# Centred output projections that feed the norms, a split 8-wide self-attention, two units for the left-over rows, and another opening

## The chip, the cores and the metric

The kernel runs on the 8 cores of one Trainium2 chip at once. Each core computes one batch row, with the same program and its own inputs; the cores don't talk to each other. The metric is the device time of the slowest core in microseconds (us). Before the change it was 336.35 us, the median of 3 runs (332.32, 336.35 and 336.51).

## What is computed

A stack of four attention layers on x (8 x 100 x 128) with a context (8 x 1444 x 96), in float32. Cut to what matters (`mha(q, kv, heads)` is softmax attention with its input projections, `ln` a layer norm over the 128 features):

```python
x = x + mha8(x, ctx) @ Wo + bo                          # layer 0, 16 heads of 8
h = x                                                    # layer 1, 16 heads of 64
h = h + mha64(ln(h), ln(h)) @ wo1 + bo1
h = h + mha64(ln(h), ctx) @ wo2 + bo2
lin, gate = split(ln(h) @ w_ff1 + b_ff1)
x = h + lin * gelu(gate) @ w_ff2 + b_ff2
x = ln(x + mha8(x, x) @ w_so + b_so)                     # layer 2, 16 heads of 8
x = ln(x + mha8(x, ctx) @ w_co + b_co)
x = ln(x + relu(relu(x @ w1 + b1) @ w2 + b2) @ w3 + b3)
x = x + mha8(ln(x), ln(x), causal) @ proj_w + proj_b     # layer 3, 16 heads of 8
x = x + mha8(ln(x), ctx) @ out_w + out_b
x = x + gelu(ln(x) @ mlp1_w + mlp1_b) @ mlp2_w + mlp2_b
```

## The kernel before

The whole stack is one program, written out by hand for each engine with a semaphore for every hand-over (`at(name, n, k)`: the k-th signal of `name` in pass n). Activations lie features by tokens (128 x 100), so that a projection is one or a few matmuls with the weights as the stationary operand. PSUM's eight banks are `PS[:, 0..7]`. Small results (projections, norm statistics) go through "tiles" that rotate over four banks in the order of a list; `tile_free`, `tile_full`, `taken` and `gone` are their hand-overs.

**Norms.** There are nine (k = 0 to 8). In each, TensorE multiplies the finished x by a centring matrix (`center`, L265, tile `c{k}`), ScalarE squares (L297), TensorE averages the squares (L265, tile `v{k}`), ScalarE takes Ln and Exp (L299, L301), and VectorE scales and adds the bias (L305, L307). Ahead of each norm stands an output projection, whose result VectorE adds to x with its bias (`add_to_x`, L311): projection, add, centring, square is a chain from engine to engine.

**Cross-attention with heads of 8** (`cross8`, three times, n = 0, 1, 2; the first is the opening). 1600 query rows (16 heads x 100) against 1444 keys are 39 units: a matmul of 128 rows x 482 keys for the row maxima (L531) and VectorE's maximum over it (L679). The last 64 rows are the left-over rows, three units of 64 rows (L533). Units go over three PSUM banks; unit i waits until the maximum of unit i - 3 has been read. After each group of nine, VectorE turns the maxima into split rows (L702, L707, L711) and TensorE transposes them (L544). From then on the scores are computed again for the exponentials (L552), ScalarE exponentiates (L648) and TensorE multiplies by the values (L562), interleaved with the remaining units. The left-over units of the opening need copies of the keys that VectorE writes (`rep_dve`, L424; L415 is their matmul).

**Self-attention with heads of 8** (`self8`, layers 2 and 3): q and k (L868), scores (L883), one maximum over four banks (L950), transposing it (L889), the shift of q (L953), scores again (L900), exponentials (L935), values (L910).

**Opening.** While the inputs arrive, TensorE runs `WARM_START` = 9 filler matmuls (L1295). Everywhere else, too, filler matmuls (`warm`, L256) stand where TensorE would wait. The biases of the first queries are matmuls of their own (L496, L501).

**GpSimd** splits the context and the biases into two float32r parts during the opening (`cross1_pool`, L1240 to L1257), each step released by a signal of VectorE (`nm_low`), and in `prep_pool` clears buffers (L365 to L374) ahead of the cross-attention of layer 2, once VectorE has written the output of norm 2.

## Time and profile before

| | before |
|---|---|
| median of 3 runs | 336.35 us (332.32, 336.35, 336.51) |
| the profiled execution's own time | 332.61 us |
| its span, slowest core (core 3) | 330.8 us |
| spans of the cores | 325.8 to 330.8 us |
| granted clock of the cores | 0.979 to 0.995 |
| TensorE, VectorE, ScalarE, GpSimd busy | 94%, 58%, 50%, 19% |

The span runs from a core's first instruction to its last; 1.8 us of the profiled time lie outside it. TensorE's busy share counts filler matmuls as well. A timeline row gives the start and the length of a group of like instructions, the operation as `output<-inputs` with shapes, how many there are, and in brackets how long the engine stood idle before it and what released it.

### The profile page before, as it was taken

The page shows a single profiled execution, that of the slowest core. Times are in us where ns is not written, and L with a number is a line of the kernel's source. Part 1 is how long each engine was busy: PE and PEld are TensorE (multiplying, and loading weights), DVE is VectorE, ACT ScalarE, POOL GpSimd, SP SyncE. Part 2 cuts the span into 40 slices and gives each one's busy share as a digit, 9 for nine tenths or more (in the row PEclk, how much of TensorE's full clock was granted, in tenths as well). Part 3 has the DMA queues.
Part 4 walks back from the last instruction along what each step waited for, and adds up shares of the span by engine and source line. Part 5 has one row for each costly group of instructions (what it writes and reads, how often), then busy time and mean ns, then how long its engine had stood idle before and what let it go on. Part 6 is the DMA issues. An engine that isn't in the chain of part 4 may idle for free.

```text
span 330.8 us, 7414 instructions; the slowest of 8 cores (325.8 to 330.8 us)
## 1 busy us (share of the span) xinstructions
PE 309.5 (94%) x3003; PEld 245.8 (74%) x3003; DVE 191.8 (58%) x410; ACT 166.2 (50%) x413; POOL 62.7 (19%) x64
## 2 busy tenths in 40 slices
PE   6998999899997999999999889899989999999987
PEld 5466676779885788878787769677778878767676
DVE  3369874527296877876533428976332345887431
ACT  1254877326266867577427123477821211377743
POOL 9046608400300000000006923000000702000000
PEclk9679999999997999999999999999999999999999
DMA  6209980000440000000006970000000682000000
GB/s 146 82 0 203 310 351 4 4 0 2 179 188 0 0 2 1 0 2 1 2 0 240 191 136 13 0 3 2 3 5 0 112 182 46 2 2 0 3 4 6
DMA packets 4565, 20.07 MB, mean 61 GB/s; under 512 B 1877, under 2 KB 2153, under 8 KB 4020
## 3 DMA queue, kind: packets, MB, share of 16 engines
q1 hardware_dynamic: 3392, 18.32, 19.0%
q0 software_dynamic: 832, 1.14, 2.4%
q8 instruction: 24, 0.39, 0.5%
q10 hardware_dynamic: 308, 0.14, 0.2%
q14 instruction: 9, 0.07, 0.1%
HBM read 12.32 MB, written 0.05 MB: 37 GB/s over the span
## 4 chain that ended last, share of the span: by engine, by line
PE 73%; DVE 18%; ACT 5%; DMA 3%; issue 2%; SPq 0%; DVEq 0%; ACTq 0%
DVE mx L679 8%; PE PS L562 8%; PE PS L552 8%; PE PS L1134 8%; PE PS L1116 6%; PE PS L256 6%; PE PS L531 5%; PE PS L1101 5%; PE PS L265 3%; DMA W<-in_w 3%; PE PS L278 2%; PE PS L330 2%; DVE mx L1210 2%; PE PS L868 1%; PE PS L544 1%
## 5 line engine op out<-in xcount | busy, mean ns | idle before, releaser
L679 DVE TENSOR_REDUCE mx<-PS 128x1 f32<-128x482 f32 (+3 forms) x117 | 69.5, 649 | 14.6 <-PE PS L531 14.5
L648 ACT ACTIVATE PT<-PS 128x400 f32<-128x400 f32 x144 | 60.2, 513 | 10.3 <-PE PS L552 9.8
L531 PE MATMUL PS<-Kcat,Qbd 128*128 128x482 f32 (+1 forms) x108 | 48.4, 453 | 0.6 <-DVE mx L679 0.2
L552 PE MATMUL PS<-Qbd,Kcat 128*128 128x400 f32 x144 | 47.1, 376 | 1.6 <-ACT Qbd L640 0.8
L256 PE MATMUL PS<-const 128*128 128x112 f32 x276 | 42.3, 277 | 0.6 <-ACT sK L932 0.6
L256 PEld LDWEIGHTS PS<-const 128*128 128x128 f32 x276 | 38.1, 192 | 2.9 <-issue 1.2
L552 PEld LDWEIGHTS PS<-Qbd,Kcat 128*128 128x128 f32 x144 | 24.8, 181 | 13.4 <-ACT PT L648 8.6
L1210 DVE TENSOR_REDUCE mx<-PS 128x1 f32<-128x482 f32 (+3 forms) x39 | 24.9, 654 | 11.7 <-PE PS L1116 11.7
L1221 DVE TENSOR_TENSOR Pl<-PS,Ph 128x512 fp32r<-128x512 f32 (+4 forms) x39 | 25.8, 662 | 6.5 <-ACT Ph L1177 6.3
L1171 ACT ACTIVATE P<-PS,shift 128x482 f32<-128x482 f32 (+1 forms) x36 | 23.7, 660 | 11.4 <-DVE shift L1217 11.3
L562 PE MATMUL PS<-PT,Vaug 128*32 128x100 f32 (+1 forms) x1152 | 29.1, 251 | 0.0
L1177 ACT ACTIVATE Ph<-PS 128x512 fp32r<-128x512 f32 (+4 forms) x39 | 22.4, 578 | 11.8 <-PE PS L1101 11.5
L562 PEld LDWEIGHTS PS<-PT,Vaug 128*32 128x32 f32 (+1 forms) x1152 | 24.5, 110 | 5.0 <-issue 2.7
L531 PEld LDWEIGHTS PS<-Kcat,Qbd 128*128 128x128 f32 x108 | 21.0, 194 | 6.9 <-DVE mx L679 3.5
L1134 PE MATMUL PS<-Ph,nhl 128*96 128x512 f32 (+1 forms) x72 | 23.5, 407 | 0.0
L1101 PEld LDWEIGHTS PS<-const,P 128*128 128x128 f32 (+1 forms) x144 | 18.1, 141 | 6.0 <-issue 0.7
L1101 PE MATMUL PS<-const,P 128*128 128x128 f32 (+1 forms) x144 | 22.2, 278 | 0.0
L691 DVE RECIPROCAL rec<-PS 128x100 f32<-128x100 f32 (+1 forms) x9 | 8.9, 990 | 22.2 <-PE PS L582 22.2
L1116 PE MATMUL PS<-ch,Qh 128*128 128x482 f32 (+3 forms) x39 | 17.7, 453 | 2.0 <-ACT P L1171 2.0
L297 ACT ACTIVATE sq<-PS 128x100 f32<-128x100 f32 x9 | 2.3, 254 | 33.9 <-PE PS L265 33.9
L365 POOL MEMSET nms<- 100x512 f32 x1 | 0.5, 529 | 85.2 <-DVE y L307 85.2
L1116 PE MATMUL PS<-ch,Ql 128*128 128x482 f32 (+3 forms) x39 | 15.3, 393 | 0.0
(232 smaller groups left out, 498.5 us busy)
## 6 DMA issues: line engine op xcount, KB each, us to landing
Kcat<-kh SPq DMA_DIRECT2D x22, 180.5 KB, 3.8
W<-in_w SPq DMA_DIRECT2D x1, 2944.0 KB, 10.4
wc<-in_w1c SPq DMA_DIRECT2D x1, 2688.0 KB, 17.9
ws<-in_w1s SPq DMA_DIRECT2D x1, 2048.0 KB, 12.2
Kcat<-kl SPq DMA_DIRECT2D x11, 180.5 KB, 3.8
W<-in_w SPq DMA_DIRECT2D x1, 1920.0 KB, 8.8
Kleft<-kh POOLq DMA_DIRECT2D x16, 45.1 KB, 4.6
W<-in_w SPq DMA_DIRECT2D x2, 320.0 KB, 8.5
```

The source lines that it names most:

```text
L256: pe.matmul(PS[:, bank, 0:112], ident, const[:, 0:112], start=True, stop=True, skip_group_check=True)
L531: last = pe.matmul(out, Qbd[:, t // 3, q0:q0 + 128], Kcat[:, t // 3, part], start=True, stop=True)
L552: pe.matmul(PS[0:TC[c], 4 + k % 3, 0:GQ], Kcat[:, g, TO[c]:TO[c] + TC[c]], Qbd[:, g, :], start=True, stop=True).then_inc(sem("st"), 1)
L562: last = pe.matmul(PS[32 * j:32 * j + 32, 7, S * g:S * (g + 1)], Vaug[0:TC[c], c, VE * h:VE * h + 32], PT8[0:TC[c], k % RING, S * j:S * (j ...
L648: act.activation(PT8[0:TC[c], k % RING, :], PS[0:TC[c], 4 + k % 3, 0:GQ], ACT.Exp, scale=S8)\
L679: dve.tensor_reduce(mx8[0:rows8(t), t, k:k + 1], PS[0:rows8(t), i % 3, 0:MC[k]], AX.X, ALU.max)\
L1101: last = pe.transpose(PS[0:TC[c], turn_bank(u), col + 128 * j:col + 128 * j + r], p1_of(4 * g + j)[0:r, TO[c]:TO[c] + TC[c]], ident[0:r, 0:r])
L1116: last = pe.matmul(PS[0:rows1(i), bank1(s), 0:MC[s % 3]], ql[:, q], cc[:, part1(s % 3)], start=(a == 0), stop=(a == 2))
L1134: last = pe.matmul(PS[0:C, 6 + g % 2, 0:width1(g)], n_[0:TC[c], c, :], x_[0:TC[c], u % SPLITS, col:col + width1(g)], start=(c == 0 and a = ...
L1171: act.activation(p1_of(i)[0:r, part1(u % 3)], PS[0:r, bank1(u), 0:MC[u % 3]], ACT.Exp, scale=S64, bias=shift1[0:r, i:i + 1], accum_out=sum ...
L1210: dve.tensor_reduce(mx1[0:r, i, s % 3:s % 3 + 1], PS[0:r, bank1(s), 0:MC[s % 3]], AX.X, ALU.max)\
L1221: last = dve.tensor_tensor(Pl[0:rows, u % SPLITS, lo:hi], PS[0:rows, turn_bank(u), lo:hi], Ph[0:rows, u % SPLITS, lo:hi].bitcast(F32), ALU ...
```

## The change

**Projections feed the norms.** For the norms 0, 1, 3, 4, 5, 7 and 8 the output weights are centred on the chip: VectorE sums each row of a weight block, scales the sums, and subtracts (`centre_sum`, `centre_sub`). The norm's tile `c{k}` is opened with the centring matrix on `xb`, which is x plus the projection's bias (`ln_open`), and the projection is accumulated straight into it (`ln_terms`). `add_to_x` and the separate centring go. `xb` is made by a new VectorE operation (`with_bias`), or, where the sum itself is still needed later (norms 0, 1, 7, 8), by running the projection once more with its raw weights (`out0` with 4 matmuls, `out1` with 8, `out5` with 1, `out6` with 4) in the gaps of the norm, and adding it after the norm's output (`residual`).

**Left-over rows.** Three units of 64 rows become two of 128 rows with two accumulating matmuls each (Qleft is padded with zeros), placed after the eighth unit; a one-column matmul moves half of the maxima to the other partitions. In the opening, both now wait for the last copy of the keys (`rep_split` 6), and two filler matmuls each stand after three of the units that follow.

**Self-attention with heads of 8.** Maximum, transposing, shift, scores go in two halves, over other banks, with other numbers of fillers.

**Opening.** The bias matmuls of the first queries go (layer 0 has no query bias), two small casts go from VectorE to ScalarE, Qleft is cleared, and `WARM_START` is 17. **GpSimd's order:** the bias split comes before the split of the context (cl after the signal 4, nh and nl after the signal 5).

```diff
-        WARM_START = 9
+        WARM_START = 17
+        CENTRED = {0: (0, 4), 1: (0, 8), 3: (8, 1), 4: (0, 4), 5: (4, 4), 7: (9, 1), 8: (0, 4)}
+        CENTRE_AT = {0: {20: 0}, 1: {20: 4, 27: 5}, 2: {20: 8}}
...
+            dve.tensor_reduce(wmean[:, 0:CENTRED[k][1]], out_weights(k), AX.X, ALU.add).then_inc(sem("w_sum"), 1)
+            dve.wait_ge(*at("w_sum", 0, 1 + list(CENTRED).index(k)))
+            dve.tensor_scalar(wmean[:, 0:CENTRED[k][1]], wmean[:, 0:CENTRED[k][1]], -1.0 / D, None, ALU.mult).then_inc(sem("w_mean"), 1)
...
+            dve.tensor_tensor(centred_all(k), out_weights(k), wmean[:, 0:count].unsqueeze(2).broadcast_to([128, count, 128]), ALU.add)\
+               .then_inc(sem("w_centred"), 1)
...
+        def ln_open(pe, k):
+
+            pe.wait_ge(*tile_free(f"c{k}"))
+            pe.wait_ge(*xb_ready(k))
+            pe.wait_ge(*centre_done(k))
+            pe.matmul(tile(f"c{k}"), center, xb[:, :], start=True, stop=False, skip_group_check=True)
+
+        def ln_terms(pe, k, rhs, lo, hi):
+            for i in range(lo, hi):
+                last = pe.matmul(tile(f"c{k}"), centred(k, i), rhs[:, i, :], start=False, stop=(i + 1 == CENTRED[k][1]),
+                                 skip_group_check=True)
+            if hi == CENTRED[k][1]:
+                last.then_inc(sem("tile_full"), 1)
...
         def ln_pe(pe, k, before=None, warm_v=WARM_V):
-            warm_tile(pe, f"c{k}", WARM_C)
-            pe.wait_ge(*x_ready(LN_X[k]))
-            dense(pe, f"c{k}", [(center, x[:, :])])
+            if k in LN_X:
+                warm_tile(pe, f"c{k}", WARM_C)
+                pe.wait_ge(*x_ready(LN_X[k]))
+                dense(pe, f"c{k}", [(center, x[:, :])])
...
-        def add_to_x(dve, name, b):
+        def residual(dve, name, b, before):
+
             dve.wait_ge(*tile_full(name))
-            dve.scalar_tensor_tensor(x[:, :], tile(name), bcol(b), x[:, :], ALU.add, ALU.add).then_inc(*taken(name))
+            dve.wait_ge(*before)
+            dve.scalar_tensor_tensor(xb[:, :], tile(name), bcol(b), xb[:, :], ALU.add, ALU.add).then_inc(*taken(name))
+
+        def with_bias(dve, b, before):
+
+            dve.wait_ge(*before)
+            dve.tensor_scalar(xb[:, :], x[:, :], bcol(b), None, ALU.add).then_inc(sem("xb_ready"), 1)
...
-        LEFT_UNITS = [3 * (QT - 1) + k for k in range(3)]
-        UNIT_ORDER = list(range(9)) + LEFT_UNITS + list(range(9, 3 * (QT - 1)))
+        LEFT_UNITS = [3 * (QT - 1) + k for k in range(2)]
+        UNIT_ORDER = list(range(8)) + LEFT_UNITS + list(range(8, 3 * (QT - 1)))
+        LEFT_SEEN = UNIT_ORDER.index(LEFT_UNITS[1]) + 1
         END = [UNIT_ORDER.index(9 * g + 8) + 1 for g in range(4)]
-        END[0] += 3
...
         def cross_q_pe(pe, n, src):
-            if n == 0:
-                pe.matmul(PS[:, 4, 0:S], rowbias("qr0", 5), ind(5, S), start=True, stop=False, skip_group_check=True)
-            pe.matmul(PS[:, 4, 0:S], wcol(n, "qr", 0), src[:, :], start=False, stop=True, skip_group_check=True)\
+            pe.matmul(PS[:, 4, 0:S], wcol(n, "qr", 0), src[:, :], start=(n == 0), stop=True, skip_group_check=True)\
...
-                last = pe.matmul(out, Qleft[:, :], Kleft[:, part], start=True, stop=True)
+                for half in range(2):
+                    pair, at_ = KC[2 * k], KO[2 * k + half]
+                    lo = 64 * (1 - half)
+                    last = pe.matmul(PS[:, i % 3, 0:pair], Qleft[:, lo:lo + 128], Kleft[:, at_:at_ + pair],
+                                     start=(half == 0), stop=(half == 1))
...
+                if i == LEFT_SEEN:
+                    pe.wait_ge(*at("left_max", n, 1))
+                    pe.wait_ge(*at("qr_split", n, 2))
+                    pe.matmul(PS[0:64, 3, 508:509], ident[64:128, 64:128], nmboth[64:128, :], start=True, stop=True,
+                              skip_group_check=True).then_inc(sem("left_moved"), 1)
                 if n and i not in VALUES and (i < 8 or i % 2 == 0) and i < END[0] + AHEAD:
                     warm(pe, 6, 1)
+                if n == 0 and len(START) <= i < END[0] + AHEAD:
+                    warm(pe, 6, 2)
...
-            name = ("proj0", "proj4", "proj6")[n]
-            pe.wait_ge(*tile_free(name))
+            ln_open(pe, 4 * n)
             for p, (lo, hi) in enumerate(PIECES):
                 pe.wait_ge(*at("on8", n, p + 1))
-                for g in range(lo, hi):
-                    last = pe.matmul(tile(name), wcol(n, "co", g), O8[:, g, :], start=(g == 0), stop=(g == 3))
-            last.then_inc(sem("tile_full"), 1)
+                ln_terms(pe, 4 * n, O8, lo, hi)
...
-                if n == 0 and i == 0:
-                    dve.tensor_copy(identR[:, :], ident).then_inc(sem("turners"), 1)
-                    dve.tensor_copy(left16R[:, :], left16).then_inc(sem("turners"), 1)
...
+                if i + 1 == LEFT_SEEN:
+                    dve.wait_ge(*at("max_read", n, LEFT_SEEN))
+                    dve.tensor_reduce(nmboth[:, :], mx8[:, QT - 1, 0:2], AX.X, ALU.max, negate=True).then_inc(sem("left_max"), 1)
                 if i + 1 in END:
                     negated_maxima(dve, n, END.index(i + 1))
+                if i in CENTRE_AT[n]:
+                    centre_sum(dve, CENTRE_AT[n][i])
+                if i - 3 in CENTRE_AT[n]:
+                    centre_sub(dve, CENTRE_AT[n][i - 3])
+                if n == 0 and i == 17:
+                    with_bias(dve, "bo0", at("x_in", 0, 16))
...
+            if g == 0:
+                dve.wait_ge(*at("left_moved", n, 1))
+                dve.tensor_tensor(nm8[0:64, QT - 1:QT], nmboth[0:64, :], PS[0:64, 3, 508:509], ALU.min).then_inc(sem("nm_max"), 1)
...
-            warm(pe, NB8, 6)
-            pe.wait_ge(*at("s8_max", k, 1))
-            for i in range(4):
-                last = pe.transpose(PS[:, QB8, S * i:S * (i + 1)], nms[:, i, :], ident[0:S, 0:S])
-            last.then_inc(sem("s8_turned"), 1)
+            warm(pe, NB8, 4)
+            pe.wait_ge(*at("s8_vc", k, 1))
+            for a in range(2):
+                pe.wait_ge(*at("s8_max", k, a + 1))
+                for i in (2 * a, 2 * a + 1):
+                    last = pe.transpose(PS[:, TURN8[a], S * i:S * (i + 1)], nms[:, i, :], ident[0:S, 0:S])
+                last.then_inc(sem("s8_turned"), 1)
+                if a == 0:
+                    warm(pe, NB8, 4)
...
+            ln_open(pe, 4 * k + 3)
+            warm(pe, FILL8, 1)
             pe.wait_ge(*at("s8_oTc", k, 1))
-            dense(pe, name, [(wcol(n, "so"), sOT[:, 0, :])])
+            ln_terms(pe, 4 * k + 3, sOT, 0, 1)
...
+            centre_sum(dve, 4 * k + 3)
+            centre_sub(dve, 4 * k + 3)
...
-            dve.tensor_reduce(dst, PS[0:S, 4:8, 0:GQ].rearrange("p m (i k) -> p m i k", k=S), AX.X, ALU.max, negate=True)\
-               .then_inc(sem("s8_max"), 1)
-            dve.wait_ge(*at("s8_turned", k, 1))
-            dve.tensor_tensor(sQ[:, 0:4, :], sQ[:, 0:4, :], four(PS[:, QB8, 0:GQ]), ALU.add).then_inc(sem("s8_shifted"), 1)
+            for a in range(2):
+                src = PS[0:S, 4:8, 2 * S * a:2 * S * a + 2 * S].rearrange("p m (i k) -> p m i k", k=S)
+                dve.tensor_reduce(dst[:, :, half8(a)], src, AX.X, ALU.max, negate=True).then_inc(sem("s8_max"), 1)
+            for a in range(2):
+                dve.wait_ge(*at("s8_turned", k, a + 1))
+                dve.tensor_tensor(sQ[:, half8(a), :], sQ[:, half8(a), :], four(PS[:, TURN8[a], 0:GQ])[:, half8(a), :], ALU.add)\
+                   .then_inc(sem("s8_shifted"), 1)
...
-            pool.wait_ge(*at("nm_low", 0, 3))
-            pool.wait_ge(*at("ctx_split", 0, 1))
-            pool.tensor_tensor(cl[0:C, :], ctxT[0:C, :], ch[0:C, :].bitcast(F32), ALU.subtract).then_inc(sem("ctx_split"), 1)
-            pool.wait_ge(*at("cn_in", 0, 16))
-            pool.tensor_copy(nh, cn_raw[:, :, :]).then_inc(sem("cn_split"), 1)
-            pool.wait_ge(*at("nm_low", 0, 4))
-            pool.wait_ge(*at("cn_split", 0, 1))
-            pool.tensor_tensor(nl, cn_raw[:, :, :], nh.bitcast(F32), ALU.subtract).then_inc(sem("cn_split"), 1)
             names, wide = slice(ROWB["qr1"], ROWB["end"]), ROWB["end"] - ROWB["qr1"]
             pool.wait_ge(*at("rowr_zero", 0, 1))
             pool.wait_ge(*at("rowb_in", 0, 32))
-            pool.wait_ge(*at("cn_split", 0, 2))
...
+            ln_pe(pe, 0, lambda j: out0(1, 4) if j else out0(0, 1), 1)
...
-            add_to_x(dve, "ff2", "bf2")
+            dve.wait_ge(*tile_full("ff2"))
+            dve.scalar_tensor_tensor(x[:, :], tile("ff2"), bcol("bf2"), x[:, :], ALU.add, ALU.add).then_inc(*taken("ff2"))
+            with_bias(dve, "b2so", gone("ff2"))
             self8_dve(dve, 1)
```

VectorE at the start of the self-attention of layer 2 (`sQ` is its q, `kl` a part of the keys of the next cross-attention, `x` the output of layer 1). Before:

```order
L1425 TENSOR_REDUCE keyrow<-const 128x1
L311 SCALAR_TENSOR_TENSOR x<-PS,bias,x 128x100
L941 COPY sQ<-PS 128x400
L357 TENSOR_TENSOR kl<-PS,kh 128x361
L946 TENSOR_TENSOR sV8<-PS,W1 100x16x8
```

and after:

```order
L1556 TENSOR_REDUCE keyrow<-const 128x1
L1558 SCALAR_TENSOR_TENSOR x<-PS,bias,x 128x100
L392 TENSOR_SCALAR xb<-x,bias 128x100
L315 TENSOR_REDUCE wmean<-W1 128x1
L317 TENSOR_SCALAR wmean<-wmean 128x1
L326 TENSOR_TENSOR W0<-W1,wmean 128x128
L1054 COPY sQ<-PS 128x400
L438 TENSOR_TENSOR kl<-PS,kh 128x361
L1059 TENSOR_TENSOR sV8<-PS,W1 100x16x8
```

Four operations now stand between x and the copy of q.

TensorE in the opening, around the left-over rows (`Kleft`, `Qleft`; L330 and L411 are steps that project the values). Before:

```order
L415 MATMUL PS<-ctxT,W0 96x480
L531 MATMUL PS<-Kcat,Qbd 128x482
L531 MATMUL PS<-Kcat,Qbd 128x480
L330 MATMUL PS<-W0,ctxT 128x128 x4
L533 MATMUL PS<-Kleft,Qleft 64x482
L330 MATMUL PS<-W0,ctxT 128x128 x4
L533 MATMUL PS<-Kleft,Qleft 64x482
```

and after:

```order
L496 MATMUL PS<-ctxT,W0 96x480
L608 MATMUL PS<-Kcat,Qbd 128x482
L613 MATMUL PS<-Kleft,Qleft 128x362 x2
L411 MATMUL PS<-W0,ctxT 128x128 x4
L613 MATMUL PS<-Kleft,Qleft 128x360 x2
L411 MATMUL PS<-W0,ctxT 128x128 x4
L608 MATMUL PS<-Kcat,Qbd 128x480
L411 MATMUL PS<-W0,ctxT 128x128 x2
```

The first left-over unit has moved ahead of a value step and of a full unit, with one unit between it and the last copy's matmul.

VectorE in the opening, in the second group and the third group of units. Before:

```order
L714 TENSOR_TENSOR nmleft<-const,nm2 64x4x2
L679 TENSOR_REDUCE mx8<-PS 128x1 x9
L702 TENSOR_REDUCE nm8<-mx8 128x3
L707 CAST nmrow<-nm8 128x3
L711 TENSOR_TENSOR nmrow<-nm8,nmrow 128x3
L679 TENSOR_REDUCE mx8<-PS 128x1 x9
```

and after:

```order
L392 TENSOR_SCALAR xb<-x,bias 128x100
L770 TENSOR_REDUCE mx8<-PS 128x1 x2
L798 TENSOR_REDUCE nm8<-mx8 128x3
L806 CAST nmrow<-nm8 128x3
L810 TENSOR_TENSOR nmrow<-nm8,nmrow 128x3
L770 TENSOR_REDUCE mx8<-PS 128x1
L315 TENSOR_REDUCE wmean<-W0 128x4
L317 TENSOR_SCALAR wmean<-wmean 128x4
L770 TENSOR_REDUCE mx8<-PS 128x1 x3
L326 TENSOR_TENSOR wo0<-W0,wmean 128x512
L770 TENSOR_REDUCE mx8<-PS 128x1 x5
```

The addition of the bias and the centring of the first output weights now stand between maxima of units.

## Rows read from the trace of the kernel before

**Rows 1.** Spans and granted clocks, two of the eight cores
```profile
core 3: 330.8 us, clock 0.979
...
core 6: 325.9 us, clock 0.995
```

**Rows 2.** The page's chain that ended last, core 3, by engine
```profile
PE 73%; DVE 18%; ACT 5%; DMA 3%; issue 2%; SPq 0%; DVEq 0%; ACTq 0%
```

**Rows 3.** Timeline, ScalarE at the first norm: start, length; core 3, core 6
```profile
65.72 0.25 ACT L297 ACTIVATE sq<-PS 128x100 f32<-128x100 f32 x1 [3.07 <-PE PS L265]
...
60.58 0.26 ACT L297 ACTIVATE sq<-PS 128x100 f32<-128x100 f32 x1 [3.08 <-PE PS L265]
```

**Rows 4.** Windows: length, busy (count) of PE, PEld, DVE, ACT, POOL; PEclk; core 3
```profile
11.00:16.00 5.00, 5.00 (x14) 2.57 (x13) 2.16 (x4) 0.82 (x2) 0.00 (x0) 0.50 0.01 4
```

**Rows 5.** Timeline, TensorE in the opening; core 6 (two rows), core 3 (last)
```profile
1.17 5.91 PE L1295 MATMUL PS<-osb 128*128 128x228 f32 x18 [1.17 <-DVE osb L1402]
7.97 1.83 PE L415 MATMUL PS<-ctxT,W 97*96 97x482 f32 x4 [0.89 <-DMA ctxT<-in_ctxT]
...
8.38 1.83 PE L415 MATMUL PS<-ctxT,W 97*96 97x482 f32 x4 [2.05 <-DMA ctxT<-in_ctxT]
```

**Rows 6.** Timeline of core 0 around the second group's maxima, and windows there
```profile
44.64 2.63 POOL L1243 TENSOR_TENSOR nhl<-cn_raw,nhl 128x1152 fp32r<-128x1152 f32 x1
...
45.39 1.91 DVE L707 CAST nmrow<-nm 128x3 fp32r<-128x3 f32 x1
...
47.43 1.35 POOL L1248 CAST rowt<-rowb 5x1408 fp32r<-5x1408 f32 x1 [0.16 <-POOL nhl L1243]
47.59 0.73 PE L544 MATMUL PS<-identR,nmrow 128*98 128x128 f32 x3 [1.98 <-DVE nmrow L711]
...
47.60:54.40 6.80, 6.80 (x64) 5.48 (x64) 0.77 (x1) 3.52 (x9) 6.46 (x5) 0.52 0.00 0
```

**Rows 7.** Timeline, GpSimd and VectorE of core 3
```profile
56.35 3.18 POOL L1251 TENSOR_TENSOR rowr<-rowb,rowt 5x1408 fp32r<-5x1408 f32 x1
...
57.14 2.61 DVE L693 TENSOR_TENSOR O<-osb,rec 128x200 f32<-128x200 f32 x1
```

**Rows 8.** Timeline of core 3, projection and norm of layer 2's self-attention
```profile
194.48 0.47 PE L265 MATMUL PS<-sOT,W 128*128 128x100 f32 x2
194.98 0.32 DVE L311 SCALAR_TENSOR_TENSOR x<-PS,bias,x 128x100 f32<-128x100 f32 x1 [0.56 <-PE PS L265]
...
195.86 0.25 ACT L297 ACTIVATE sq<-PS 128x100 f32<-128x100 f32 x1 [4.71 <-PE PS L265]
```

**Rows 9.** Timeline of core 3, TensorE in the first norm and behind it
```profile
66.33 1.51 PE L256 MATMUL PS<-const 128*128 128x112 f32 x12
...
67.91 3.81 PE L739 MATMUL PS<-y,ws 128*128 128x100 f32 x32
```

**Rows 10.** Timeline of core 3, VectorE in layer 2's cross-attention
```profile
209.44 5.18 DVE L679 TENSOR_REDUCE mx<-PS 128x1 f32<-128x482 f32 x9
...
218.15 2.36 DVE L679 TENSOR_REDUCE mx<-PS 128x1 f32<-128x482 f32 x4 [1.17 <-PE PS L531]
```

**Rows 11.** Timeline of core 6, the opening's last copy of keys and units around it
```profile
20.47 1.05 PE L330 MATMUL PS<-W,ctxT 97*128 97x128 f32 x8
...
21.02 0.70 DVE L424 SCALAR_TENSOR_TENSOR Kleft<-Kleft,bias,PS 96x480 fp32r<-96x480 f32 x1
```

**Rows 12.** Timeline of core 3, layer 2's self-attention
```profile
180.33 4.91 POOL L374 MEMSET Kcat<- 32x5776 f32 x1
...
182.18 0.57 DVE L941 COPY sQ<-PS 128x400 f32<-128x400 f32 x1 [1.23 <-PE PS L868]
...
184.42 0.96 PE L883 MATMUL PS<-sK,sQ 8*100 8x100 f32 x32
...
185.45 1.82 DVE L950 TENSOR_REDUCE nms<-PS 100x16 f32<-100x1600 f32 x1 [1.87 <-PE PS L883]
```

**Rows 13.** VectorE groups by form: busy us, mean ns of one
```profile
L693 DVE TENSOR_TENSOR O<-osb,rec 128x100 f32<-128x100 f32 x6 | 1.7, 279 | 0.2
```

212 lines of the change are left out of this document (141 added, 71 removed).

## The prediction

> **What bounds the kernel now.** The cores' spans come first: they run from 325.9 to 330.8 us with one program, and the longer ones have the lower granted clock [rows 1]. So the metric is set by the core that lost most to the clock. The chain that ended last puts 73% on TensorE and 18% on VectorE [rows 2]: what counts is what TensorE waits for, and the maxima where VectorE is behind.
>
> Where core 3 and core 6 part is seen at the square of the first norm: 65.72 against 60.58 us, 5.1 apart [rows 3], and the end of the span is 4.9 apart. The windows show why: from 11 to 16 us core 3 has a granted clock of 0.50, the lower level of 1.2 GHz, in which TensorE is busy throughout and gets 14 matmuls done [rows 4]; core 6's mean clock of 0.995 leaves no room for such a stretch [rows 1]. Ahead of it core 3's TensorE had stood 2.05 us waiting for the context, after fillers of 5.15 us; core 6 stood 0.89 us after 5.91 [rows 5], and kept its clock. I read this as: an idle of about 2 us lets the clock fall, one of 0.9 does not. Core 0 shows the same in the middle: a 3-element cast of VectorE took 1.91 us while GpSimd's subtraction of 2.63 us ran, TensorE stood 1.98 us, and from 47.6 to 54.4 us the clock is 0.52 [rows 6]. Core 3 has a VectorE product of 2.61 us beside a GpSimd subtraction of 3.18 [rows 7]; half the size of it takes 0.28 elsewhere [rows 13]. So VectorE is held while GpSimd subtracts.
>
> I sum from core 6, whose opening is undisturbed (325.9), and add what I expect to be lost to the clock again.
>
> **A, the projections.** From the projection's start to the square is 1.38 us now: matmul, add, centring, square (194.48, 194.98, 195.86) [rows 8]. Without the add and the centring the square starts where the add did, at 194.98: 0.88 us less. Seven norms have it (0, 1, 3, 4, 5, 7, 8): -6.2. The opening matmul of the tile stands where fillers stood. Added: the raw projections. In the gap of a norm TensorE does six fillers in 1.51 us and then waits 0.07 for y [rows 9]; three more matmuls ahead of them are six passes at 0.12 (3.81 over 32 [rows 9]), 0.7, and push the next stage by 0.6. That is norm 0; norm 8 has five fillers and loses 0.4; for norm 1 the fillers behind it go, for norm 7 it is one matmul: +1.0.
>
> **A, the centring.** Inside the cross-attentions of n = 1 and 2 VectorE is behind, with nine maxima in a row taking 5.18 us, and then idle for 1.17 [rows 10]; the subtraction over 512 columns takes about 0.7 (from 0.57 for 400 columns, the copy of q [rows 12]). TensorE has up to three units in flight and feels part of it: between 0 and 0.7, I take +0.45 each, +0.9. In the opening the subtraction has two SBUF inputs and falls beside GpSimd's bias subtraction of 3.18 us, now released by the signal 3, as the product in [rows 7] did. Behind the signal stand four maxima at 0.58 (5.18 over nine), the sums and the scaling (1.1 together): the subtraction is due 3.45 us after it. GpSimd does a cast of 1.35 [rows 6] and its 3.18 with gaps of 0.2, and ends 4.75 after it. Held for 1.3, and then 0.5 of its own length shows: +1.8; if free, +0.5.
>
> **A, the bias additions.** `with_bias` is a new VectorE operation of at most 0.32 (the add it stands for [rows 8]). One stands between maxima of the opening: +0.3. Three stand after a norm's output with slack: 0. The one before the self-attention of layer 2 is the one that I weigh most. There x is ready 0.6 us after GpSimd begins its memset of 4.91 us (180.33 to 185.24), and memset and x both follow from the output of norm 2, so they stay side by side. What VectorE does now in that stretch reads PSUM (the copy of q, 182.18) [rows 12] and isn't held. `with_bias` reads and writes SBUF alone, like the cast of [rows 6]. No row has a memset as the holder. Bounds: 0.3 us of VectorE time, all hidden (q comes 1.2 us after x), or held to 185.24. Held, the rest follows: `with_bias` 0.3, the centring's three operations 0.5, q's copy 0.57, a key part 0.53; the scores start at 187.8 rather than 184.42 [rows 12]: +3.4, with TensorE idle 3.9 us. I take held, as the only held rows are of operations between SBUF buffers and none of those in the trace ran freely beside a long GpSimd one.
>
> The Trainium skill ("SBUF — State Buffer", section "Who interferes with whom") says that a copy, cast or tensor_scalar of VectorE from SBUF to SBUF in its two-port mode and GpSimd shut each other out for a whole instruction, whatever GpSimd does, while an operation with two SBUF inputs is only held by a GpSimd one that reads. By that, a memset holds `with_bias`, and the sum would be the same as mine; it also says that reductions are never held. Rows 6 agree for the cast (1.91 us), rows 7 for two inputs (2.61 us); a memset's part in it no row here shows.
>
> **B, the left-over rows.** In n = 1 and 2 VectorE sets the pace [rows 10]; three maxima of 0.58 become two of about 0.45 (362 columns for 482), less two small operations of 0.2: between 0 and -0.8, I take -0.45 each, -0.9. In the opening the first left-over unit needs the copy that ends at 21.7 (21.02 + 0.70) [rows 11], and its place is ahead of the value step that now starts at 20.47, so at about 20.2: TensorE waits 1.5 us, with the value steps (1.05 us for eight passes [rows 11]) queued behind. VectorE has a maximum less to do, and the wait gives back part: between 0 and 1.5, I take +0.8. Of the fillers after three units a pair is four passes, 0.5 us [rows 9]; of 1.5 some 0.8 should show, as units wait for maxima there anyway: +1.6 in all.
>
> **C, the self-attention in halves.** The maximum of 1.82 us [rows 12] in two halves lets the transposing, the shift (0.57) and the scores of the first half start 0.9 earlier; the second half ends as before, and what is gained is the overlap of the shift and half of the scores: -0.45 each, -0.9.
>
> **D, the opening.** Four passes of bias matmuls go, at 0.2 each: -0.85. Eight more fillers are 16 passes; one costs between 0.13 (112 columns for 228, [rows 9]) and 0.33 (5.91 over 18, start included [rows 5]). With 0.19 they are 3.0 us and end at 10.1 rather than 7.1, where the context's first matmul stood at 7.97: 2.1 us late, of which a part is hidden by inputs that come later still. I take 1.45: +0.6 net, bounds -0.85 and +1.3. For cores like 3 the idle of 2.05 us goes, and with it the 5.1.
>
> **E, GpSimd's order.** The subtraction that held the cast on core 0 now follows a later signal; the gain of 4.0 is core 0's alone, and not core 6's: 0.
>
> Sum: 325.9 - 6.2 + 1.0 + 0.9 + 1.8 + 0.3 + 3.4 + 1.6 - 0.9 - 0.9 + 0.6 = 327.5. **The clock.** Two new idles are as long as those ahead of a fall: 3.9 us in the self-attention and 1.8 us in the opening. A fall in the self-attention halves a stretch that is bound by VectorE and ScalarE in part, so I take less than the 5.1 of the opening's fall: 2.0, and 1.2 for the other on the slowest core: 330.7. With the 1.8 us outside the span (332.61 less 330.8): **forecast 332.5 us**, the profiled execution's own time again (332.61), and 1.1% under the median of 336.35. That median is 3.7 above the profiled execution; two of three runs had what core 3 and one more fall show, so I expect the runs after to spread upwards likewise, and let the range hold it.
>
> **Rivals.** (1) *The memset doesn't hold `with_bias`.* For it: no row shows it; a memset reads nothing. Against: above. It takes 3.4 and 2.0 away: 332.5 - 5.4 = 327.1. (2) *The other side: the centring's scaling in the opening is held.* It is a `tensor_scalar` within SBUF and comes about 0.3 us before GpSimd's bias subtraction starts. If it is later, as on a core with slower units, it stands held for the whole 3.18 us [rows 7] instead of the subtraction's 1.3, units stop for 3 us more and the clock stays down for longer: +3.2 and +1.6 (half of the slow opening's 5.1, less what is in already), 337.3, slower than before. It decides when the scaling slips by 0.3 us. (3) *The change doesn't do what it says: the norm's square is as late as before*, because the opening matmul of the tile waits for `xb` or the centred weights, or because the accumulation takes what the add took. Half of the 6.2 lost: 335.6. Against: `xb` is ready long before in all seven. (4) *The clock stays up everywhere*, with the holds as forecast: 329.3.
>
> **Chances.** Forecast 0.45 (its own range 329.5 to 336, by the clock's 3.2 taken once or twice, and 325.9's own lead over others); rival 1 0.27; rival 2 0.08; rival 3 0.10; rival 4 0.10. The range reaches from rival 1's case with a gain of 1.6 more (the opening's holds away) to rival 2 with 1.7 more: 325.5 to 339. A measurement of this kernel tells about 2% from no change, 329.6 and 343.1 on the median. Faster takes rival 1, and rival 4 by half, and little of the rest: 0.35; slower by 2%: 0.05; same 0.60.
>
> **What would show it.** The square's start after each projection (0.5 us); the start and length of `with_bias` beside the memset of Kcat, and the scores after it; the subtraction of `wo0` and the scaling in the opening beside GpSimd's bias subtraction; TensorE's wait ahead of the left-over unit; the granted clock of cores 1 and 3 from 11 to 21 us, and of all cores behind the scores of layer 2; and that no core has a long cast in 44 to 48 us. The prediction is wrong if VectorE isn't held, or if the cores' clocks fall elsewhere for other reasons.

## The result, and the profile after

The changed kernel takes 335.6 us, the median of 12 runs (334.6 to 346.39), beside 333.59 us for the kernel before on the same chips (12 runs, 330.23 to 337.24). The ratio is 1.009, 95% interval 1.007 to 1.011: a little slower, clear of noise and less than 2%. Ratios compare executions of the same rounds and leave out slow ones, in which the cores of one die show a lower clock or which lie over 1.5% above the fastest of their kernel (here 1 of 12 after, 5 of 12 before). The medians are over all executions; the ratio of the two medians is 1.006. The 336.35 us ahead of the prediction was a median of three runs only; over twelve it is 2.8 us lower, while the changed kernel hardly varies (11 of its 12 runs lie between 334.6 and 335.9). The profiled execution took 335.53 us, with a span of 333.7 on the slowest core.

Spans and granted clocks after, four of the cores, to [rows 1]:

```profile
core 0: 332.8 us, clock 0.974
core 1: 333.7 us, clock 0.969
...
core 4: 330.4 us, clock 0.990
...
core 6: 330.0 us, clock 0.990
```

Every core of before had a stretch of low clock somewhere; what is new is one behind the start of layer 2's self-attention, at 183 us or later, on all eight. The chain that ended last is much as before, to [rows 2]:

```profile
PE 77%; DVE 17%; ACT 4%; issue 2%; DVEq 0%
```

The timeline of core 1 at the start of layer 2's self-attention, to [rows 12] (start, length):

```profile
178.38 4.91 POOL L455 MEMSET Kcat<- 32x5776 f32 x1
179.04 4.32 DVE L392 TENSOR_SCALAR xb<-x,bias 128x100 f32<-128x100 f32 x1
179.23 4.13 DVE L315 TENSOR_REDUCE wmean<-W 128x1 f32<-128x128 f32 x1
...
183.89 0.57 DVE L1054 COPY sQ<-PS 128x400 f32<-128x400 f32 x1
...
185.04 1.17 PE L262 MATMUL PS<-const 128*128 128x112 f32 x4 [3.73 <-DVE kl L438]
186.13 1.67 PE L986 MATMUL PS<-sK,sQ 8*100 8x100 f32 x32
```

The bias addition (L392) takes 4.32 us and ends 0.07 after the memset; the record of the sums behind it (L315) starts early and ends with it, at 183.36. q's copy comes at 183.89, 4.9 us after x where it was 1.2; TensorE stands 3.73 us, and the scores come 3.6 us late. Then the windows (length, busy and count of PE, PEld, DVE, ACT, POOL, granted clock, DMA share and GB/s), core 1:

```profile
176.00:183.40 7.40, 5.04 (x35) 3.91 (x33) 5.72 (x6) 3.18 (x5) 7.18 (x3) 1.00 0.68 197
183.40:200.50 17.10, 15.17 (x141) 13.29 (x142) 5.46 (x13) 1.56 (x2) 6.32 (x12) 0.50 0.72 142
200.50:206.00 5.50, 4.80 (x41) 4.49 (x40) 2.26 (x7) 1.57 (x5) 0.00 (x0) 1.00 0.01 3
```

The granted clock is 0.50 (1.2 GHz) for 17.1 us, nearly to the end of the self-attention. On core 6 the stretch is 6.8 us:

```profile
184.10:190.90 6.80, 6.54 (x54) 6.20 (x55) 2.56 (x5) 0.00 (x0) 5.13 (x11) 0.50 0.81 133
190.90:200.00 9.10, 7.92 (x109) 6.50 (x107) 2.27 (x8) 2.45 (x5) 0.00 (x0) 1.00 0.77 170
```

Cores 0, 3 and 7 have 13.7 us of it, core 1 17.1, the others 6.8. The squares of the norms say where time went. In us, cores without a low clock in the stretch unless named (before: mostly core 6 of the profiled run; after: core 6):

| stretch | before | after | forecast of the difference | measured |
|---|---|---|---|---|
| start to norm 0 | 60.58 | 64.84 | +3.4, +1.2 by the clock | +4.3 |
| norm 0 to 1 | 20.22 | 19.72 | -0.3 | -0.5 |
| norm 2 to 3 | 21.92 | 26.75 (core 6), 29.75 (core 1) | +2.1, +2.0 by the clock | +4.8, +7.8 |
| norm 3 to 4 | 48.64 | 47.86 | -0.9 | -0.8 |
| norm 4 to 5 | 10.53 | 9.78 | -0.9 | -0.75 |
| norm 6 to 7 | 17.06 | 16.14 | -1.3 | -0.9 |
| norm 7 to 8 | 48.64 | 47.79 | -0.9 | -0.85 |

At norm 3 itself, core 6, the projection now runs straight into the square, 0.50 us from start to start, to [rows 8]:

```profile
197.59 0.47 PE L342 MATMUL PS<-sOT,W 128*128 128x100 f32 x2
...
198.09 0.25 ACT L371 ACTIVATE sq<-PS 128x100 f32<-128x100 f32 x1 [4.19 <-PE PS L342]
```

The opening on core 5, TensorE, to [rows 5] and [rows 11]:

```profile
1.17 8.31 PE L1411 MATMUL PS<-osb 128*128 128x228 f32 x34 [1.17 <-DVE osb L1530]
9.32 1.78 PE L496 MATMUL PS<-ctxT,W 97*96 97x482 f32 x4
...
21.79 0.57 PE L613 MATMUL PS<-Kleft,Qleft 128*128 128x362 f32 x2 [1.55 <-DVE Kleft L505]
...
39.52 0.48 PE L608 MATMUL PS<-Kcat,Qbd 128*128 128x482 f32 x1 [1.57 <-DVE mx L770]
```

and VectorE and GpSimd there, to [rows 7]:

```profile
34.69 0.40 DVE L317 TENSOR_SCALAR wmean<-wmean 128x4 f32<-128x4 f32 x1
...
36.94 1.96 DVE L326 TENSOR_TENSOR wo<-W,wmean 128x512 f32<-128x512 f32 x1
...
35.15 3.20 POOL L1358 TENSOR_TENSOR rowr<-rowb,rowt 5x1408 fp32r<-5x1408 f32 x1
```

The fillers last to 9.5 here and to 10.9 on core 2, so no core stands ahead of the context's matmul, and no core has a low clock in the opening. The first left-over unit waits 1.55 us. The subtraction (L326) is held until GpSimd's ends at 38.35 and is done at 38.90; it stops the units for 1.57.

### The profile page after: what moved, and what is told of

It is laid out like the page before. It is cut to its first block, busy times and chain, and to the rows that moved or that the text cites. A ratio compares the mean times of both kernels' runs of the same rounds, so it can differ in the third digit from the quotient of the medians.

```text
span 333.7 us, 7512 instructions; the slowest of 8 cores (330.0 to 333.7 us)
## 1 busy us (share of the span) xinstructions
PE 310.7 (93%) x3028; PEld 252.4 (76%) x3028; DVE 202.2 (61%) x436; ACT 166.7 (50%) x415; POOL 63.0 (19%) x64
## 4 chain that ended last, share of the span: by engine, by line
PE 77%; DVE 17%; ACT 4%; issue 2%; DVEq 0%
PE PS L262 8%; PE PS L643 8%; PE PS L1249 8%; DVE mx L770 7%; PE PS L633 7%; PE PS L1231 6%; PE PS L1216 5%; PE PS L608 5%; PE PS L1411 3%; PE PS L411 2%; PE PS L284 2%; DVE mx L1325 2%; PE PS L342 2%; PE PS L271 1%; PE PS L625 1%
## 5 line engine op out<-in xcount | busy, mean ns | idle before, releaser
L770 DVE TENSOR_REDUCE mx<-PS 128x1 f32<-128x482 f32 (+2 forms) x114 | 68.3, 643 | 11.2 <-PE PS L608 10.1
L608 PE MATMUL PS<-Kcat,Qbd 128*128 128x482 f32 (+1 forms) x108 | 47.0, 440 | 2.6 <-DVE mx L770 2.2
L262 PE MATMUL PS<-const 128*128 128x112 f32 x242 | 41.4, 300 | 3.7 <-DVE kl L438 3.7
L262 PEld LDWEIGHTS PS<-const 128*128 128x128 f32 x242 | 37.3, 212 | 6.1 <-DVE sQ L1054 3.9
L633 PEld LDWEIGHTS PS<-Qbd,Kcat 128*128 128x128 f32 x144 | 24.9, 181 | 13.2 <-ACT PT L737 8.7
L1325 DVE TENSOR_REDUCE mx<-PS 128x1 f32<-128x482 f32 (+3 forms) x39 | 24.9, 654 | 11.6 <-PE PS L1231 11.5
L608 PEld LDWEIGHTS PS<-Kcat,Qbd 128*128 128x128 f32 x108 | 20.2, 189 | 7.5 <-DVE mx L770 4.6
L1231 PE MATMUL PS<-cl,Qh 128*128 128x482 f32 (+3 forms) x39 | 15.3, 392 | 0.0
## 6 DMA issues: line engine op xcount, KB each, us to landing
ws<-in_w1s SPq DMA_DIRECT2D x1, 2048.0 KB, 10.8
```

Of the source, the lines that this page charges most:

```text
L262: pe.matmul(PS[:, bank, 0:112], ident, const[:, 0:112], start=True, stop=True, skip_group_check=True)
L608: last = pe.matmul(out, Qbd[:, t // 3, q0:q0 + 128], Kcat[:, t // 3, part], start=True, stop=True)
L633: pe.matmul(PS[0:TC[c], 4 + k % 3, 0:GQ], Kcat[:, g, TO[c]:TO[c] + TC[c]], Qbd[:, g, :], start=True, stop=True).then_inc(sem("st"), 1)
L770: dve.tensor_reduce(mx8[:, t, k:k + 1], PS[:, i % 3, 0:cols], AX.X, ALU.max)\
L1231: last = pe.matmul(PS[0:rows1(i), bank1(s), 0:MC[s % 3]], ql[:, q], cc[:, part1(s % 3)], start=(a == 0), stop=(a == 2))
L1325: dve.tensor_reduce(mx1[0:r, i, s % 3:s % 3 + 1], PS[0:r, bank1(s), 0:MC[s % 3]], AX.X, ALU.max)\
```

## The experiments

**The bias addition moved** (from the start of the self-attention to behind its shifts; in the same place the centring of its output weights):

```diff
-            with_bias(dve, "b2so", gone("ff2"))
             self8_dve(dve, 1)
...
+            if n == 1:
+                with_bias(dve, "b2so", gone("ff2"))
+                centre_sum(dve, 3)
+                centre_sub(dve, 3)
             for a in range(2):
                 part = slice(2 * S * a, 2 * S * a + 2 * S)
```

> The bias addition ahead of layer 2's self-attention and the three operations of its centring are moved behind the shifts of that self-attention, where VectorE waits for the exponentials. Theory (held by the memset, then the clock): q's copy is 1.2 us after x again, TensorE's idle of 3.73 us is gone, no core has a low clock between 183 and 201 us, norm 3's square comes about 20.6 us after norm 2's (28.97 on the slow cores, 26.8 on the others now), and the time falls by 6 to 8 us against the changed kernel, to 328 to 330. Rival (the clock falls there for another reason, such as the halves' shorter matmuls): the hold of 3.6 us goes, the low clock stays, the time falls by 3.6.

Measured: 326.92 us (4 runs, 326.68 to 327.37), 0.985 of before (0.980 to 0.991). Norm 2 to norm 3 is 20.88 us on all cores, no core has a low clock there, and the slowest span is 325.6. That is 8.7 us off the changed kernel, more than the hold, and 1 us under the 328 to 330 expected.

**The memset moved instead:**

```diff
+                if n == 1:
+                    pool.wait_ge(*at("w_mean", 0, 3))
                 pool.memset(Kcat[96:128, :, :].bitcast(F32), 1.0).then_inc(sem("ones_k"), 1)
```

> Nothing of VectorE is moved: only GpSimd's memset of Kcat waits until the centring's scaling in layer 2 is done. Theory (the memset is the holder): the bias addition takes about 0.3 us, the scaling 0.15, and the time is within 1 us of the kernel that moves the operations, 329 to 331, the transfers of the key copies starting about 1 us later. Rival (the operations themselves or the input they wait for are slow): the addition still takes over 4 us and the time stays at 335.6.

Measured: 327.04 us (326.69 to 327.2), and the timeline of core 2:

```profile
179.06 0.27 DVE L392 TENSOR_SCALAR xb<-x,bias 128x100 f32<-128x100 f32 x1
...
179.56 0.15 DVE L317 TENSOR_SCALAR wmean<-wmean 128x1 f32<-128x1 f32 x1
...
179.84 4.91 POOL L457 MEMSET Kcat<- 32x5776 f32 x1 [1.49 <-DVE wmean L317]
```

The same operations in the same place take 0.27 and 0.15 us. The memset was the holder; its later start and that of the transfers behind it cost nothing that can be measured. I had expected 329 to 331.

**The addition with two inputs**, in its place, beside the memset:

```diff
-            dve.tensor_scalar(xb[:, :], x[:, :], bcol(b), None, ALU.add)
+            dve.tensor_tensor(xb[:, :], x[:, :], bcol(b).broadcast_to([128, S]), ALU.add)
...
```

The scaling of the centring of layer 2 is rewritten in the same way, as a product with a column of the averaging matrix.

> The changed kernel with everything in its place, but the bias addition ahead of layer 2's self-attention and the scaling of its centring written as operations with two inputs in SBUF (x plus the bias column repeated, the sums times a column of the averaging matrix) instead of one input and a scalar. Theory by the Trainium skill (SBUF - State Buffer, Who interferes with whom): two inputs are held by a GpSimd operation that reads, not by a memset, which only writes; then both run freely, in 0.3 and 0.15 us, and the time is about 327. Rival (whatever goes between SBUF buffers is held by any long GpSimd operation): 4.3 us again, and 335.6.

Measured: 326.95 us (median of 5, 326.69 to 350.7). Timeline of core 1:

```profile
178.32 4.91 POOL L461 MEMSET Kcat<- 32x5776 f32 x1
...
178.97 0.26 DVE L396 TENSOR_TENSOR xb<-x,bias 128x100 f32<-128x100 f32 x1
...
179.46 0.16 DVE L318 TENSOR_TENSOR wmean<-wmean,const 128x1 f32<-128x1 f32 x1
```

The same sum in a form with two inputs runs in 0.26 us inside the memset, and the scaling in 0.16. So beside a memset it isn't "anything between SBUF buffers" that is held, as I had put it, but the form with one input. Beside a GpSimd subtraction, which reads, two inputs don't help: the opening's subtraction (L326) has two and took 1.96 us there, 0.68 elsewhere. The Trainium skill ("SBUF — State Buffer", section "Who interferes with whom") told the two forms apart beforehand: a VectorE operation with two SBUF inputs contends with a GpSimd instruction that reads SBUF, not with one that only writes it, while a `tensor_scalar` that runs in the two-port mode contends with GpSimd. The trace agrees with it in both, 4.32 and 0.26 us.

**One operation added to the kernel before:**

```diff
             add_to_x(dve, "ff2", "bf2")
+            dve.wait_ge(*gone("ff2"))
+            dve.tensor_scalar(xb[:, :], x[:, :], bcol("b2so"), None, ALU.add)
...
```

> The kernel before, with a single operation more: the bias addition from x into an unused buffer, right behind x in front of layer 2's self-attention. Theory: it is held to the end of the memset, 4.3 us, q's copy and the scores come about 3.2 us late, TensorE stands over 3 us and the clock falls: 5 to 8 us slower than the kernel before, 339 to 341. Rival (it takes the whole set of four operations, or the order around them): under 1 us.

Measured: 339.18 us (4 runs, 336.4 to 351.09), 1.019 of before (1.009 to 1.030). Core 5:

```profile
181.53 4.32 DVE L1429 TENSOR_SCALAR xb<-x,bias 128x100 f32<-128x100 f32 x1
...
182.72 3.13 DVE L942 COPY sQ<-PS 128x400 f32<-128x400 f32 x1
...
186.02 0.67 PE L257 MATMUL PS<-const 128*128 128x112 f32 x4 [2.23 <-DVE kl L358]
186.62 0.96 PE L884 MATMUL PS<-sK,sQ 8*100 8x100 f32 x32
```

The copy of q (L942) is queued behind the addition; its record ends with it, at 185.85. An operation of 0.3 us whose result nothing reads costs 5.4 us between the medians (3 to 10 by the interval): the rest of the change isn't needed for it. The slowest core, 5, also has a fall of 10.2 us in the opening, as two cores of before had; the stretch from norm 2 to norm 3 is free of that: 21.9 us on every core of before, 23.6 to 27.8 here. TensorE stands 2.23 us on all eight cores, and what follows differs: 13.7 us at 0.50 on three cores, 3.4 on four, and none on core 1, whose 23.55 us are the hold alone.

**Fillers in the hole**, the hold left as it is:

```diff
+            if n == 1:
+                warm(pe, NB8, 15)
             pe.wait_ge(*at("s8_qc", k, 1))
```

> 15 fillers are put where TensorE stands 3.73 us, ahead of its wait for q's copy in layer 2; VectorE is held as before. It measures the clock's part by itself. Theory: the addition still takes 4.3 us, the clock stays up, and the time falls by the clock's part alone, 2.8 on most cores and 5 to 5.8 on the slow ones, to 330 to 332. Rival (the clock falls from something else than the idle): the time stays at 335.6.

Measured: 330.25 us (median of 10, 329.95 to 347.38), 0.992 of before (0.990 to 0.995). Core 7:

```profile
178.87 4.32 DVE L392 TENSOR_SCALAR xb<-x,bias 128x100 f32<-128x100 f32 x1
...
180.97 3.50 PE L262 MATMUL PS<-const 128*128 128x112 f32 x30
```

The addition takes 4.32 us as before, TensorE is kept busy, and no core has a low clock behind it: norm 2 to norm 3 is 24.03 us on all eight. This splits the loss: 335.6 - 330.25 = 5.35 us are the clock's, 330.25 - 326.92 = 3.3 us the hold's own (3.15 between the stretches, 24.03 and 20.88). Against 24.03 the stretch of the changed kernel is 2.7 us longer with 6.8 us of low clock, 4.9 with 13.7 (28.96 on core 0) and 5.7 with 17.1: 0.33 to 0.40 us for each us at 0.50.

**The opening's centring moved** (`CENTRE_AT` of the opening from 20 to 33):

> Built on the kernel with the bias addition moved (326.9 us). The opening's centring of the first output weights is moved from the 21st and 24th unit to the 34th and 37th, where GpSimd is between two of its operations. Theory: the subtraction takes about 0.7 us rather than 1.96, the scaling 0.15 rather than 0.40, TensorE's idle of 1.57 us ahead of a unit is gone, and the first norm's square comes 1.3 to 1.8 us earlier: 325.2 to 325.6. Rival (the subtraction's own length is the cost, wherever it stands): at most 0.5 us less, 326.4 or more.

Measured: 326.58 us (324.92 to 326.68). VectorE on core 1:

```profile
47.43 0.17 DVE L317 TENSOR_SCALAR wmean<-wmean 128x4 f32<-128x4 f32 x1
...
49.21 0.68 DVE L326 TENSOR_TENSOR wo<-W,wmean 128x512 f32<-128x512 f32 x1
```

0.68 us rather than 1.96. From the context's first matmul to the first square core 0 takes 53.08 us instead of 54.35 (1.27 less; the theory had 1.3 to 1.8), and seven cores have spans of 321.8 to 323.2. The eighth, 324.8, has a low clock of 3.4 us at 99 us and started its context late; the metric is the slowest core, so little arrives. The one run in which every core's granted clock is 1.000 took 324.92. My expectation of 325.2 to 325.6 was nearly right of the opening and wrong of the time. A gain of some tenths of a us in the median is within the spread of these kernels (326.68 to 327.37 for the one with the addition moved), so here and below the stretches are the measure, and the time only for the larger ones.

**The left-over units after the ninth unit** (`range(8)` to `range(9)`, the place before):

> Built on the kernel with the bias addition moved (326.9 us). The two left-over units stand after the ninth unit rather than the eighth, in all three cross-attentions. Theory: in the opening the wait of 1.55 us ahead of the first becomes about 1.1, as a unit runs in it, and the first norm's square comes 0.3 to 0.5 us earlier: 326.4 to 326.6. Rival (the wait is hidden by the maxima): no change, 326.9.

Measured: 326.43 us (325.61 to 327.04). The wait ahead of the first left-over unit, core 1:

```profile
22.98 0.57 PE L614 MATMUL PS<-Kleft,Qleft 128*128 128x362 f32 x2 [0.44 <-DVE Kleft L505]
```

0.44 us rather than 1.55, and the opening is 1.12 us shorter on core 0 (53.23 from context to square), more than twice what I expected. Four cores now have a low clock of 3.4 us near 282, in layer 3. The two combinations below with this order have it as well, and the best version, which keeps the old order there, doesn't.

**No fillers between the opening's units:**

```diff
-                if n == 0 and len(START) <= i < END[0] + AHEAD:
-                    warm(pe, 6, 2)
```

> Built on the kernel with the bias addition moved (326.9 us). The six fillers after three units of the opening are left out. Theory of the prediction (0.8 of their 1.5 us show): 326.1. Rival (TensorE waits there for the maxima anyway): no change, or slower where the clock falls in the idle that they filled.

Measured: 325.25 us (325.16 to 325.67); 53.48 us from context to square on core 0, 0.87 less: the 0.8 of the prediction. The time falls by more, 1.67 us, and lies under the 326.1 expected: no core has a low clock in the profiled execution, where six had 3.4 us of it near 100 us with the addition moved. Why is not shown.

**Nine fillers at the start** (`WARM_START` from 17 to 9):

> Built on the kernel with the bias addition moved (326.9 us). 9 fillers at the start rather than 17. Theory: on cores whose context comes early the first square is 1.3 to 2 us earlier than now (63.6 to 65.2), on cores that then stand for about 2 us the clock falls from 11 us on and the first square comes 3 to 4 us later; the slowest core sets the time: 329 to 331, with a spread of 4 us or more between runs. Rival (the clock holds in the opening without the eight fillers, as the bias matmuls are gone): 325 to 326.

Measured: 325.75 us (325.33 to 326.37). The context's first matmul stands at 7.1 to 8.5 us instead of 9.2 to 10.8. Core 0 waited longest:

```profile
1.17 5.19 PE L1416 MATMUL PS<-osb 128*128 128x228 f32 x18 [1.17 <-DVE osb L1535]
8.54 1.02 PE L496 MATMUL PS<-ctxT,W 97*96 97x482 f32 x2 [2.17 <-DMA ctxT<-in_ctxT]
```

Its idle of 2.17 us is longer than the 2.05 ahead of core 3's fall in the profile before [rows 5], and its clock stayed up: no core had a low clock in the opening, and none of the four runs shows the 5 us of such a fall in its time. My expectation was wrong, and the rival's 325 to 326 came. The reading in the prediction that an idle of about 2 us lets the clock fall doesn't hold as it stands. Core 3 of before had a second idle of 0.45 us ahead of the bias matmuls, which are gone; whether that is what differs no run shows. In these runs the eight fillers buy nothing and cost 1.2 us of the time.

**The halves of the self-attention in turn**, each step waiting for both halves of the one ahead:

```diff
-                pe.wait_ge(*at("s8_max", k, a + 1))
+                pe.wait_ge(*at("s8_max", k, 2))
...
```

> Built on the kernel with the bias addition moved (326.9 us). The two halves of the 8-wide self-attention no longer overlap: transposing waits for both maxima, both shifts for both transposings, the scores for both shifts, the exponentials for all scores; the fillers stand between these steps. Theory of the prediction (the overlap is worth 0.45 in each of the two layers): 327.8. What the trace shows so far (from norm 2 to norm 3 20.88 us, against 21.9 before, of which 0.88 is the projection's): the halves are worth 0.1 to 0.2 each, 327.2. Rival: more than 1 us, 328.5, as each hand-over costs.

Measured: 335.59 us (median of 9, 334.09 to 335.86), far from all three expectations. It doesn't price the overlap: the fillers had moved too, and TensorE now waits where it had not. Core 3, timeline and windows:

```profile
185.05 0.65 PE L994 MATMUL PS<-const,nms 100*128 100x100 f32 x4 [1.03 <-DVE nms L1065]
```

```profile
182.00:185.30 3.30, 2.27 (x44) 2.03 (x44) 1.89 (x2) 0.00 (x0) 2.99 (x5) 1.00 0.99 205
185.30:195.50 10.20, 9.24 (x93) 7.71 (x92) 2.19 (x8) 1.56 (x2) 4.12 (x9) 0.50 0.76 143
```

An idle of 1.03 us, and the clock is 0.50 for 10.2 us behind it. The same idle stands on all eight cores: two have 10.2 us of low clock in this layer, three 3.4, three none. All cores lost it in layer 3.

**The undivided self-attention put back**, with its banks and fillers, on the kernel with the addition moved:

> Built on the kernel with the bias addition moved (326.9 us), with the undivided 8-wide self-attention of before, its banks and its fillers, in both layers. If the halves are worth 0.45 each: 327.8; by the trace (0.1 to 0.2 each): 327.2, and from norm 2's square to norm 3's 21.0 us instead of 20.88. Rival (the halves cost as much as they gain): 326.9.

Measured: 327.16 us (327.02 to 327.46) against 326.92. Norm 2 to norm 3 is 21.02 us rather than 20.88, norm 6 to norm 7 16.17 rather than 16.14: the halves, with their fillers, are worth 0.14 and 0.03 us.

**One filler between the halves of the values**, instead of four:

```diff
-                    warm(pe, FILL8, 4)
+                    warm(pe, FILL8, 1)
```

> Built on the kernel with the bias addition moved (326.9 us), with one filler instead of four between the two halves of the multiplication by the values, in both layers. Theory (these fillers hold the second half for 0.5 to 0.8 us, in which the gain of the halves ends): from norm 2's square to norm 3's 20.2 to 20.4 us instead of 20.88, and 325.5 to 326 in all. Rival (the second half waits for its exponentials anyway): 326.9.

Measured: 326.51 us (326.44 to 327.45), not the 325.5 to 326 expected. With four fillers, core 1 of the kernel with the addition moved:

```profile
187.96 0.55 PE L1021 MATMUL PS<-sPT,sV 100*32 100x100 f32 x16 [0.60 <-ACT sPT L1046]
188.44 1.15 PE L262 MATMUL PS<-const 128*128 128x112 f32 x8
189.52 0.55 PE L1021 MATMUL PS<-sPT,sV 100*32 100x100 f32 x16
```

and with one, core 0:

```profile
187.28 0.55 PE L1021 MATMUL PS<-sPT,sV 100*32 100x100 f32 x16 [0.60 <-ACT sPT L1046]
187.76 0.47 PE L262 MATMUL PS<-const 128*128 128x112 f32 x2
188.17 0.55 PE L1021 MATMUL PS<-sPT,sV 100*32 100x100 f32 x16
```

The second half starts 0.89 us after the first instead of 1.56, and norm 2 to norm 3 is 20.2 us on cores 0 and 6. So the four fillers held back 0.67 us, more than the 0.45 forecast for the halves. Whether the undivided form, which has two fillers there, would gain as much with one, no run shows. Norm 6 to norm 7 is 0.65 us shorter on all cores, with no low clock there. On the other six cores the clock is low from 190 us on for 3.4 us and the stretch is 21.2 to 21.4 us. Core 1 and core 0, windows:

```profile
190.00:193.40 3.40, 3.40 (x17) 3.40 (x18) 0.81 (x3) 0.05 (x1) 0.00 (x0) 0.50 0.65 147
```

```profile
190.00:193.40 3.40, 2.94 (x22) 2.45 (x20) 0.90 (x4) 0.89 (x3) 0.00 (x0) 1.00 0.73 121
```

**Combinations.** The addition and the opening's centring moved, the left-over units after the ninth, no fillers between units; with 17 and with 9 fillers at the start:

> The bias addition moved, the opening's centring later, the left-over units after the ninth unit, and no fillers in the opening's units, together; 17 fillers at the start as in the changed kernel. If the three gains in the opening (1.27, 1.12 and 0.87 us from the context's first matmul to the first square) add up: 3.2 off, 323.7 to 324.2. Rival (they overlap, as maxima set the pace once TensorE isn't late): 1.5 to 2 off, 325.

> The same with 9 fillers at the start. If no core stands for 2 us ahead of the context's first matmul: 1.5 us less again, 322.5; if one does in some runs, these runs are 4 to 5 us longer and the spread shows it. Rival (the time is set by the inputs, not the fillers): the same as with 17.

Measured: 326.4 us (326.31 to 326.47) and 323.86 us (323.6 to 325.48). The opening's gains do add up where the clock stays up: cores 1, 3 and 7 take 51.2 us from context to square with 17 fillers, 3.1 less than 54.35, beside a sum of 3.26. Core 0 takes 52.42, with a low clock of 3.4 us at 50 us that it had not had. With less filling, five cores of the first and three of the second have such a stretch between 47 and 54 us, and some another near 98 or 280, three in all on cores 2 and 6 of the first, its slowest. So both times missed what I expected of adding up (323.7 to 324.2, and 322.5).

**The best version** moves the subtraction to one unit after the sums, moves the left-over units in the opening only, has one filler between the value halves, none in the opening's units, and 11 at the start:

> The bias addition moved, the opening's centring at the 34th and 35th unit, the left-over units after the ninth unit in the opening alone, no fillers in the opening's units, one filler between the halves of the values, and 11 fillers at the start. If the gains add up and no new idle lowers the clock: 321.5 to 322.5. Rival (short idles that add up lower the clock at 48 or 98 us, as in the earlier combination): 323.5 to 324.5.

Measured: 322.35 us (6 runs, 322.02 to 323.51), 0.966 of before (0.962 to 0.970) and 13.2 us less than the changed kernel:

```profile
core 2: 316.6 us, clock 1.000
...
core 4: 320.5 us, clock 0.989
```

That is within the 321.5 to 322.5 expected. 3.9 us still lie between its cores, with the clock low for 3.4 us once or twice on five of them.

## Why the prediction was wrong

The forecast was 332.5 us, 1.1% under the median of before; the kernel takes 335.6, 0.9% above it. The time lies in the range, the direction is missed. Rival 3 has the same number, 335.6, by a mechanism that didn't happen. By steps:

- **The hold of the bias addition** (forecast +3.4, TensorE idle 3.9): right, at 3.3 by time and 3.73 of idle. The working was not as exact as that: the terms named behind the memset's end at 185.24 add up to 187.1, not 187.8; the fillers ahead of the scores (L257 in the kernel before with one operation more, 0.67 us) are not among them. The reason was half right: I took held because every held operation was between SBUF buffers. Two inputs aren't held by a memset (e9_two_inputs), so rival 1 would have been right for one other way of writing the same sum.
- **The clock behind it, the step that failed.** "A fall in the self-attention halves a stretch that is bound by VectorE and ScalarE in part, so I take less than the 5.1 of the opening's fall: 2.0." It costs 5.35 us on the metric. That other engines bound the stretch in part was right: a us at 0.50 costs 0.33 to 0.40 us here, and 0.46 in the opening of before (from context to square 57.34 us on core 3, with 10.2 us of low clock, and 52.61 on core 6). What I had no term for is how long the clock stays down on the core that sets the time: the low stretch varies from 6.8 to 17.1 us and costs 2.7 to 5.7. My 2.0 is under that of the kindest core.
- **The base.** The 3.7 us between the median of three runs and the profiled one I read as a spread that the change would keep. The changed kernel has hardly any, since every core has its fall in every run; and against twelve runs of before my forecast would have been 0.3% under it. The "1.1% faster" compared a sum made for the profiled execution (332.61, so no change) with a median that lay 3.7 higher. The direction hung on this too: with 5.35 for the clock in place of 2.0 the forecast is 335.85, still under 336.35 and over 333.59.
- **The opening**: forecast +4.6 in all, measured +4.3 on core 6, by errors that cancel. The clock didn't fall there (1.2 forecast), after idles of 1.55 and 1.57 us; the start of the context moved by 2.5 us on core 6, where I took 1.45. The parts from context to square were right or near: the hold of the centring 1.27 (1.3 of the 1.8 forecast; what its own length costs, 0.5 forecast, no run shows), the fillers 0.87 (0.8), the left-over wait 1.55 (1.5), of which 1.1 shows where I took 0.8. Rival 2, the scaling held, came within 0.06 us: the scaling took 0.40 instead of 0.17 us, to 35.09, beside the cast ahead of GpSimd's subtraction, which starts at 35.15.
- **The norms**: forecast -0.88 each. From the projection to the square of norm 3 it is 0.50 us instead of 1.38, and the stretches are 0.75 to 0.85 shorter, norm 4 to 5 by 0.75, where nothing else of the change stands. Rival 3 is out.
- **The halves** were over-sized: 0.45 each forecast, 0.14 and 0.03 measured, with four fillers in the way of the second half.
- **The left-over rows and the centring in layers 2 and 3** cancel as forecast: norm 3 to 4 is 0.8 less, norm 7 to 8 0.85, about what the norm alone gives. The two were not run apart.
- **GpSimd's order** did what it says: no cast of VectorE is held near 45 us, and core 0 has no low clock there.

Added up on the slowest core: the span was forecast at 330.7 and is 333.7; 3.7 us more than forecast in layer 2, 0.7 less in the opening.

What stays open: why the same idle of 3.73 us is followed by 6.8 us of low clock on some cores and 17.1 on another, and why a low stretch of 3.4 us that starts at 95 to 103 us comes and goes between cores and runs in both kernels (some 1.2 us each).
